# Two layers of attention and feed-forward on one core: the split of the int5 scale search, eight search units in the attention's first steps, and a new tail

## What was changed

- The first part runs 7 trials, the attention 9 (72 units instead of 64).
- Of the attention's units, numbers 0 to 7 (`extra`) are done one in each of steps -8 to -1, beside numbers 8 to 15, so these eight steps hold two units each; all of these sixteen are ordinary ones. Later steps hold one unit each. Late ones are the odd numbers from 17 to 59 (22 instead of 26). From step 0 on, unit s + 16 stands where unit s + 8 stood.
- The buffers of the ring (`near`, `off`) are handed to the units by a new rule.
- The feed-forward's 24 squares on VectorE are made by ScalarE, as the first eight were.
- The lists of calls of the first part and of the tail stand in a new order on every engine. The tail begins at the same step, 50, and holds six units (66 to 71 instead of 58 to 63).

```diff
 class LateSearch(Search):
-    LAST, RINGS = 52, 55
+    EXTRA, HEAD, LAST, RINGS, LATER = 8, 16, 60, 63, 2
...
+            if n < self.EXTRA:
+                self.near_of[n], self.off_of[n] = 2 + n % 2, 2
+            elif n < self.HEAD:
+                self.near_of[n], self.off_of[n] = n % 2, n % 2
+            elif self.is_late(n):
+                self.near_of[n], self.off_of[n] = 2 + half, 1 + half
+            else:
+                self.near_of[n] = n % 4 if n >= self.RINGS else half
+                self.off_of[n] = (2, 1, 0)[n % 3] if n > self.LAST else 0
...
+    def extra(self, s):
+        return range(s, s + 1) if 0 <= s < self.EXTRA else ()
+
+    def position(self, n):
+        return 2 * n if n < self.EXTRA else 2 * (n - self.EXTRA) + 1 if n < self.HEAD else n
+
     def is_late(self, n):
-        return n % 2 == 1 and n < self.LAST
+        return n % 2 == 1 and self.HEAD <= n < self.LAST
...
-        EARLY, LOADED = 8, STEPS - 4
-        find = LateSearch(nc, sb, sem, "c", NB, EARLY)
+        EARLY, LOADED = 16, STEPS - 4
+        find = LateSearch(nc, sb, sem, "c", 7)
...
 # ScalarE, each step
                 highs(s + 3, 1)
+                extra_rounds(s - FIRST)
                 find_round(s + EARLY)
                 values(s + 1)
                 squares_q(s + 8)
                 exps(s + 4, 0)
                 square_k(s + 8)
-                if not find.is_late(s + EARLY):
-                    find_square(s + EARLY)
+                extra_squares(s - FIRST)
+                find_square(s + EARLY)
                 exps(s + 4, 1)
...
 # VectorE, each step
                 add(s - 1)
-                if not find.is_late(s - 1 + EARLY):
-                    find_total(s - 1 + EARLY)
-                if find.is_late(s - 3 + EARLY):
-                    find_total(s - 3 + EARLY)
+                extra_totals(s - 1 - FIRST)
+                find_total(s - 1 + EARLY)
+                find_late_total(s - 3 + EARLY)
                 rests(s + 3, 0)
                 turn_q(s + 6)
                 rests(s + 3, 1)
-                if not find.is_late(s + EARLY):
-                    find_distance(s + EARLY)
+                extra_distances(s - FIRST)
+                find_distance(s + EARLY)
                 maxima(s + 4, 1)
...
 # VectorE, tail
-            def square(i, k):
-                n = FK * i + k
-                dve.wait_ge(rect_done, n + 1)
-                part(dve, g_lo, n - 1)
-                nc.vector.tensor_tensor(sq[:, n % 2], rect[:, n % 2], rect[:, n % 2], ALU.mult).then_inc(sq_done, 1)
...
-            square(1, 0)
             stat(3)
+            g_rest(1, 0)
+            g_rest(1, 1)
             z_low(2, 0)
-            square(1, 1)
-            g_rest(1, 0)
...
 # ScalarE, tail
             rectify(2, 1)
-            z_high(3, 1)
-            g_high(2, 0)
+            g_square(2, 1)
             g_high(2, 1)
```

More of the change, by code:

```diff
@@ L135, with __init__ @@
 class LateSearch(Search):
-    LAST, RINGS = 52, 55
-    def __init__(self, nc, sb, sem, name, first, ahead):
+    EXTRA, HEAD, LAST, RINGS, LATER = 8, 16, 60, 63, 2
+    def __init__(self, nc, sb, sem, name, first):
         super().__init__(nc, sb, sem, name, first)
@@ L147, in __init__ @@
         self.made_at, self.near_of, self.off_of, self.near_before, self.off_before = {}, {}, {}, {}, {}
[L148 to L154, removed]
+        order = sorted(range(units), key=self.position)
+        for n in order:
+            half = n // 2 % 2
+            if not self.is_late(n):
+                self.made_at[n] = len(self.made_at) + 1
+            if n < self.EXTRA:
[7 more added lines that the diff above has]
+                self.off_of[n] = (2, 1, 0)[n % 3] if n > self.LAST else 0
             for table, before in ((self.near_of, self.near_before), (self.off_of, self.off_before)):
-                before[n] = max((m for m in range(n) if table[m] == table[n]), default=None)
+                before[n] = next((m for m in reversed(order[:self.position(n)]) if table[m] == table[n]), None)
         self.total_at = {}
-        for s in range(-ahead, units):
-            for n in (s + ahead - 1, s + ahead - 3):
-                if 0 <= n < units and self.is_late(n) == (n == s + ahead - 3):
+        for s in range(units):
+            for n in self.extra(s - 1):
+                self.total_at[n] = len(self.total_at) + 1
+            for n, late in ((s + self.EXTRA - 1, False), (s + self.EXTRA - 1 - self.LATER, True)):
+                if self.EXTRA <= n < units and self.is_late(n) == late:
                     self.total_at[n] = len(self.total_at) + 1
+    def extra(self, s):
+        return range(s, s + 1) if 0 <= s < self.EXTRA else ()
+    def position(self, n):
+        return 2 * n if n < self.EXTRA else 2 * (n - self.EXTRA) + 1 if n < self.HEAD else n
     def is_late(self, n):
-        return n % 2 == 1 and n < self.LAST
+        return n % 2 == 1 and self.HEAD <= n < self.LAST
     def near(self, n):
@@ L689, in _ @@
             up(2, 2)
+            turn_kt(1)
+            up(2, 3)
+            readout(6)
             turn(1, 4)
+            up(3, 0)
             down(2, 0)
-            up(2, 3)
+            ctx_kv(2)
+            up(3, 1)
+            up(3, 2)
             down(2, 1)
-            turn_kt(1)
-            up(3, 0)
             down(2, 2)
-            up(3, 1)
             down(2, 3)
-            ctx_kv(2)
-            up(3, 2)
+            up(3, 3)
+            up(4, 0)
+            turn(1, 5)
@@ L701, in _ @@
+            turn_kt(2)
+            readout(7)
             down(3, 0)
-            up(3, 3)
             down(3, 1)
+            up(4, 1)
+            up(4, 2)
+            ctx_kv(3)
             down(3, 2)
[L705 to L709, removed]
+            up(4, 3)
+            turn(1, 6)
             down(3, 3)
+            up(5, 0)
             turn_kt(3)
-            up(4, 2)
             down(4, 0)
-            readout(7)
@@ L715, in _ @@
-            up(4, 3)
             down(4, 1)
-            turn(1, 6)
+            turn(2, 0)
+            down(4, 2)
             ctx_kv(4)
[L719 to L722, removed]
             piece_rest(12)
             piece_rest(13)
+            piece_rest(14)
+            piece_rest(15)
+            piece_rest(16)
+            piece_rest(17)
+            turn_kt(4)
+            piece_rest(18)
+            ctx_kv(5)
+            up(5, 1)
             up(5, 2)
+            down(4, 3)
@@ L916, in _ @@
             piece_low(6)
-            probs_high(1)
[L918 to L923, removed]
+            fp4_copy(1, 0)
+            turn(0, 3)
+            piece_low(7)
+            fp4_copy(1, 1)
+            turn(0, 4)
+            fp4_load(2, 0)
+            exps(1)
+            fp4_load(2, 1)
+            turn(0, 5)
+            probs_high(1)
             exps(2)
@@ L1003, in _ @@
             gelu(2, 3)
-            find_square(5)
-            find_square(6)
+            find_square(4)
+            kt_high(1)
+            gelu_high(2, 3)
+            gelu(3, 0)
+            gelu_high(3, 0)
+            find_square(5)
+            ctx_squares(2)
+            gelu(3, 1)
+            gelu(3, 2)
+            gelu_high(3, 1)
+            turn(1, 4)
+            gelu_high(3, 2)
+            find_round(6)
+            find_round(7)
+            gelu(3, 3)
+            gelu_high(3, 3)
@@ L1006, in _ @@
+            find_square(6)
+            find_square(7)
+            kt_high(2)
+            gelu(4, 0)
+            gelu_high(4, 0)
+            turn(1, 5)
+            find_round(8)
+            gelu(4, 1)
+            find_square(8)
+            gelu_high(4, 1)
+            gelu(4, 2)
+            ctx_squares(3)
+            gelu_high(4, 2)
+            gelu(4, 3)
+            turn(1, 6)
             find_round(9)
-            gelu_high(2, 3)
+            gelu_high(4, 3)
             find_round(10)
-            find_square(7)
@@ L1037, in _ @@
+            kt_high(4)
+            piece_low(17)
+            find_round(17)
+            turn(2, 0)
+            piece_low(18)
+            ctx_squares(5)
+            find_square(17)
+            gelu(5, 1)
+            gelu(5, 2)
+            gelu_high(5, 1)
+            gelu_high(5, 2)
+            piece_low(19)
             find_round(18)
+            kt_high(5)
             find_round(19)
[L1039 to L1042, removed]
@@ L1082, in _ @@
-            find_square(27)
-            find_round(31)
-            piece_low(13)
             gelu_high(5, 3)
             gelu(6, 0)
+            find_square(18)
+            find_square(19)
+            gelu_high(6, 0)
+            turn(1, 7)
+            find_round(20)
+            find_round(21)
+            find_round(22)
+            find_square(20)
+            find_square(21)
+            find_square(22)
+            gelu(6, 1)
+            gelu(6, 2)
+            gelu_high(6, 1)
+            piece_high(20)
@@ new lines, in _ @@
+            piece_high(21)
+            piece_high(22)
```

(210 more changed lines are left out.)

1314 lines of the change are left out of this document (544 added, 770 removed).

## The program it belongs to

```python
# x (8, 256, 256), ctx (8, 64, 256)
x = x + L0_xattn(layernorm(x), ctx, mask)       # one head, keys = values = ctx
x = x + L0_ffn(layernorm(x), up, up_bias, down, down_bias)    # weights quantized to mxfp4, gelu
x = x + L1_xattn(layernorm(x), ctx, wq, wk, wv, wo, wk_ctx, wv_ctx, q_norm_w, k_norm_w)
#   16 query heads, 4 key heads of 128, rms norm and rope on q and k,
#   causal over 256 own keys, 64 context keys in front
x = x + L1_ffn(layernorm(x), w_fc, w_proj)      # relu(x @ fc.T)**2 @ proj.T, weights quantized:

SHRINKS = np.linspace(0.4, 1.0, 16)
def mse_quant_dequant(w):                       # blocks of 64 along the input dimension
    base = max(amax(abs(wb)), 1e-8) / 15
    for s in SHRINKS:                           # 16 trials, the least squared error wins
        scale = base * s
        deq = clip(round(wb / scale), -15, 15) * scale
        err = sum((deq - wb) ** 2)
        # keep the scale if err < best_err
    return clip(round(wb / best_scale), -15, 15) * best_scale
```

## Where the time went without the edit

| | |
|---|---|
| time, median of 3 runs | 849.64 us (847.38 to 850.88) |
| the profiled execution's own time | 848.03 us |
| its span | 845.9 us |
| VectorE (DVE) busy | 755.6 us, 89% |
| TensorE (PE) busy | 705.9 us, 83% |
| ScalarE (ACT) busy | 699.6 us, 83% |
| GpSimd (POOL) busy | 530.5 us, 63% |
| mean granted TensorE clock | 0.946 |
| first q projection of the attention (in the chain of waits) | starts at 250.36 us |

### Its profile

One profiled execution on the slowest core, in us unless ns is written; L12 is line 12 of the kernel. 1 busy time (PEld: TensorE's weight loads), 2 busy tenths in 40 slices (PEclk: granted clock), 3 DMA queues, 4 the chain that ended last, 5 costly groups with the idle time before them and its releaser, 6 DMA issues.

```text
span 845.9 us, 19016 instructions
## 1 busy us (share of the span) xinstructions
PE 705.9 (83%) x5912; PEld 518.1 (61%) x5980; DVE 755.6 (89%) x1782; ACT 699.6 (83%) x2207; POOL 530.5 (63%) x954
## 2 busy tenths in 40 slices
PE   2774796886616799999999999999998878889997
PEld 2333474555303577777777777777776656656665
DVE  4799888998886999999999999999999799997654
ACT  2563798999985999999999999999998877765542
POOL 4713452455308999889899898898976557456200
PEclk9986898998959999999999999999999999999999
DMA  9512000002090264535355446354543525630001
GB/s 246 187 50 100 1 1 1 2 1 100 16 183 11 53 99 85 93 73 97 76 91 86 81 87 94 75 91 82 89 76 62 95 47 110 107 69 26 1 26 51
DMA packets 175684, 61.74 MB, mean 73 GB/s; under 512 B 155616, under 2 KB 173280, under 8 KB 175328
## 3 DMA queue, kind: packets, MB, share of 16 engines
q1 hardware_dynamic: 172656, 57.78, 34.1%
q10 hardware_dynamic: 2928, 2.75, 1.2%
HBM read 16.46 MB, written 2.10 MB: 22 GB/s over the span
## 4 chain that ended last, share of the span: by engine, by line
DVE 38%; PE 12%; ACT 10%; issue 6%; POOL 3%; DMA 0%; POOLq 0%; DVEq 0%; SPq 0%; ACTq 0%
DVE c_parts L2845 8%; DVE c_smax L2827 8%; DVE c_rs L2794 4%; PE c_p_s L2084 4%; ACT c_p_s L2296 3%; DVE err L222 3%; DVE vf_lo L2863 3%; DVE c_rc L2789 3%; DVE c_qT_lo L2818 3%; PE c_p_y L2100 2%; PE c_p_o L2100 2%; ACT c_parts L2309 2%; ACT c_junk L2271 2%; DVE off L187 1%; PE c_p_q L1950 1%
## 5 line engine op out<-in xcount | busy, mean ns | idle before, releaser
L2296 ACT ACTIVATE c_p_s<-c_p_s,c_nbias,c_qrms 128x192 f32<-128x192 f32 (+1 forms) x256 | 166.9, 768 | 12.8 <-POOL c_nbias L2618 12.7
L2309 ACT ACTIVATE c_parts<-c_p_s,c_rinv 128x192 bf16<-128x192 f32 (+1 forms) x256 | 131.6, 690 | 4.6 <-DVE c_rinv L2836 4.3
L2845 DVE SCALAR_TENSOR_TENSOR c_parts<-c_p_s,c_rinv,c_parts 128x192 bf16<-128x192 f32 (+1 forms) x256 | 110.8, 477 | 4.0 <-ACT c_parts L2309 3.9
L2296 ACT ACTIVATION_READ_ACCUMULATOR c_p_s<-c_p_s,c_nbias,c_qrms 128x1 f32 x256 | 107.0, 435 | 0.0
L1998 PE MATMUL c_p_s<-c_kT,c_qT_hi 128*128 128x128 bf16 (+1 forms) x512 | 102.0, 250 | 0.0
L2827 DVE TENSOR_REDUCE c_smax<-c_p_s 128x1 f32<-128x192 f32 (+1 forms) x256 | 95.4, 416 | 2.3 <-PE c_p_s L1998 2.1
L2271 ACT ACTIVATE c_junk<-c_p_q 128x128 bf16<-128x128 f32 x256 | 81.5, 502 | 10.6 <-PE c_p_q L1950 10.6
L2553 POOL TENSOR_TENSOR c_rot<-c_rc,c_rs 128x512 f32<-128x512 f32 x64 | 82.0, 1282 | 6.2 <-DVE c_rs L2794 3.5
L2570 POOL TENSOR_TENSOR c_rms<-c_mean,neghalf 128x5 f32<-128x5 f32 x64 | 75.6, 1181 | 0.7
L2271 ACT ACTIVATION_READ_ACCUMULATOR c_junk<-c_p_q 128x1 f32 x256 | 74.3, 433 | 0.0
L2045 PE MATMUL c_p_y<-wo_hi,vf_hi 128*128 128x256 bf16 x256 | 69.8, 273 | 3.9 <-DVE vf_lo L2863 3.0
(11 more groups left out here) (260 smaller groups left out, 2832.2 us busy)
## 6 DMA issues: line engine op xcount, KB each, us to landing
X<-in_x ACTq DMA_DIRECT2D x4, 512.0 KB, 11.4
vc<-in_wq SPq DMA_DIRECT2D x1, 2048.0 KB, 7.5
vc<-in_wo SPq DMA_DIRECT2D x1, 2048.0 KB, 7.9
vc<-a_zero SPq DMA_DIRECT2D x2, 1024.0 KB, 9.2
c_pT<-c_parts SPq DMA_TRANSPOSE x128, 3.3
out<-X SPq DMA_DIRECT2D x8, 256.0 KB, 2.5
vc<-in_up SPq DMA_DIRECT2D x2, 512.0 KB, 8.8
vc<-in_down SPq DMA_DIRECT2D x2, 512.0 KB, 12.6
```

Of the source, the lines that this page charges most:

```text
L2296: last = nc.scalar.activation(s, s, ACT.Exp, bias=nbias[:, n % 4, t:t + 1], scale=qrms[:, 2 * j + i, t:t + 1], accum_out=rsum[:, n % 4, t: ...
L2309: last = nc.scalar.activation(parts[:, j % 2, i, at], p_s[n % 3][:, at], ACT.Copy, scale=rinv[:, n % 4, t:t + 1])
L2845: last = nc.vector.scalar_tensor_tensor(parts[:, j % 2, i, ALL + OFF[t]:ALL + OFF[t] + ROW[t]], p_s[n % 3][:, at], rinv[:, n % 4, t:t + 1] ...
```

## Expected

Limits by place: VectorE and ScalarE full at the first part's end, little free time on both in the early steps, TensorE in the tail. 849.6 - 8.9 + 5 - 2.5 = 843.2 us; predicted 843, range 836 to 851 us.

## Measured

Run time went down by 0.95%.

The changed kernel takes 841.51 us (median of 4 runs, 841.36 to 842.69) against 850.06 us before (847.38 to 850.88): a ratio of 0.9905, with a 95% interval of 0.9886 to 0.9924. The forecast was 843.0 us.

What follows compares the result with a forecast made beforehand.

Steps and rivals of the forecast that it cites:

- The first part: End of the first part, 230 to 240 us: only search units run, so taking out 8 units at 1.11 us saves 8.9 us.
- The first eight steps: Attention's first eight steps: added ScalarE and VectorE work of 15.4 and 14.4 us, partly fitting free time, charged 5 us.
- The steady steps: Attention from step 0 on: each step holds the same work as before, so the steady stretch only shifts.
- The tail, "at most 5.5 us are to be had": Last two windows: TensorE busy 39.3 of 40 and 41.3 of 46 us; new order may close gaps, 2.5 us taken.
- The strongest way to end slower: Early steps: second unit delays the projection chain, 12 to 15 us in all, tail gains nothing, 855 us; slower 0.12.
- What the squares do: Tail: 24 squares leave VectorE for ScalarE, only 18 to 22 us busy per window, but TensorE is nearly full there.

## Review

### Why the forecast of the time was right while two of its steps were wrong

The main cause of the measured gain is the new order of calls in the tail. It shortens the last thirteen attention steps (from ScalarE's copy of step 50 to its copy of step 63) from 106.6 to 94.8 us, and it does so with the squares on either engine; with the 24 squares on ScalarE the feed-forward behind them stays as long as before (91.7 against 91.3 us). The new tail with its squares, put alone into the old kernel, took 839.4 us against 850.0. The forecast was 843 us, from a sum of -8.9 us in the first part, +5 us in the attention's first steps and -2.5 us in the tail; the change measures 841.5. The traces have -1.1 to -2.4 us, +5 to +6 us and -11.4 us in these places. That the time came out right is luck: a miss of 6.5 to 8 us in the first part and one of 9 us in the tail, with opposite signs, cancelled.

- **The first part: missed.** The prediction took 8.9 us off for the 8 units that leave it, since at its end, from 230 to 240 us, it saw only search units run. The units' price was slightly low, because two of the 18 VectorE instructions counted there belong to other work (`xT_lo` at 234.30 us, `kcT_lo` at 237.89 us): with the old order kept and the units cut out, the search was done 9.7 us sooner. But the next block started only about 1 us sooner (249.1 against 250.4 us; 251.4 us is the mean of five kernels with the old first part). A second chain ended at the same place: SyncE issues ten DMAs there, from 229.2 to 248.8 us, and SyncE has no column in the windows that the prediction read. The DMA engines' share does stand there, at 0.85 of that stretch, and went unread. "TensorE and GpSimd do nothing" was no proof that the search was the only thing left. The new order starts these issues 7.1 us earlier, and then the search itself ends hardly sooner (248.97 against 249.65 us): VectorE is busy 8.3 us less in the first 250 us (206.2 against 214.4), nearly all of it turned into idle time earlier in the part.
- **The first eight steps: right.** Forecast 5 us longer; from the attention's first q projection to the copy of step 1 it is 55.5 us after 50.5. The reasoning by free time held: VectorE and ScalarE are now full (44.1 and 43.4 of the 45 us from 255 to 300). The steady steps behind them only shift, as was forecast: from the copy of step 1 to that of step 50 it is 347.6 us in the mean of five kernels with one unit in each early step, and 347.7 us in the mean of five with two.
- **The tail, "at most 5.5 us are to be had": wrong, and the largest miss.** The prediction took 2.5 us, from TensorE's idle time in the last 86 us, and 11.4 us came. For the stretch that it looked at it was right that next to nothing can be had: the end stage, from the copy of step 63 on, takes 91.3 and 91.7 us, and the squares alone on ScalarE gave 849.8 us against 850.0. But the new order acts ahead of that, where VectorE sets the pace and stood idle 9.1 of 107 us, and some 4 us of its work could be put off to the end stage. One call explains about a third: with a single 0.2 us bias on GpSimd moved ahead of a layer norm, the old kernel took 847.6 us against 851.1. The bias had its maximum at 650.6 us and ran at 656.2 us, behind five calls that stand ahead of it in GpSimd's stream, and ScalarE's next exponential waited 4.7 us for it; once moved, it ran ahead of them and the exponential waited no longer. The Trainium skill, Perfetto Trace Analysis, in the section Per-engine timelines, calls VectorE, ScalarE and GpSimd strictly first in, first out; this trace agrees, with the 4.7 us that ScalarE lost to the bias's place. The other two thirds were not traced to calls.
- **The strongest way to end slower,** two units in each early step delaying the projections by 12 to 15 us in all, did not come; 5 us did.
- **What the squares do:** the prediction named them as relief of an engine that isn't the limit. This holds in the old order, where moving them alone changed nothing (ratio 0.9993, 0.9980 to 1.0006). In the new order it doesn't hold: both kernels with the new order ahead of the last copy and the squares on VectorE gave nothing (852.7 against 850.0 us, 850.3 against 849.7 us), with 9 to 12 us lost in the end stage. How much of that a list written for VectorE squares would get back is open.

The split of the trials, which the change is named for, is not where the gain is: the kernel is about 2 us slower with it than with the new tail alone (841.5 against 839.4 us).

### What to carry to other kernels

Before work is taken off the end of a block, list what every queue does there, SyncE's DMA issues included; the windows of the compute engines don't show it. In a list that is woven by hand, look for waits on short instructions: when a 0.2 us result is waited for 4.7 us, the call stands too late in its engine's stream, and moving it may be worth more than moving work. And judge an order and the work it was written for together: here the squares' move gained nothing in the old order, and the new order gained nothing in the two lists that were tried with the squares left on VectorE.

### What the runs showed of the hardware

- In the kernel before, ten DMAs from SBUF to SBUF kept SyncE issuing for 19.6 us in a row (0.6 to 4.3 us each). With the eighth trial cut out of the first part and its old order kept, the next block started 0.7 us after the last issue, with the DMA engines' share at 1.08, so it did not wait for the data. The Trainium skill, DMA: Bandwidth & Descriptors, section Issuing engines are not separate DMA queues, says that issuing from several engines saves only the sequencer's time to initiate, usually small beside the DMA itself; in this case that time was nearly as long as the 22.0 us in which the data moved (230.6 to 252.6 us).
- With five of the ten issued by GpSimd, the issues took 10.7 us on SyncE, the data moved for 22.2 us as before, and the time didn't fall (846.2 us, against 843.9 us with SyncE alone). The next block started at 254.1 us, 12 us after the last instruction and the last issue, 0.5 us after the last of GpSimd's DMAs had landed (253.6 us), and 1.5 us before the last of SyncE's did (255.6 us). That a block which issues DMAs from GpSimd doesn't end before they have landed fits these times, but was not tried by itself.
